# Expert-weight casts spread over more of the expert stage, constants filled by GpSimd, row maxima spread, and the residual add without a per-token subtraction

### Which function is being tuned?

```python
# x: (8, 2048, 1024) float32; 16 heads of 64; attention in chunks of 512 with the chunk before
x = x + layernorm(attention(layernorm(x)) @ w_out)
#   attention: causal inside the chunk, all of the previous chunk, softmax over both
t = rmsnorm(layernorm(x)) * norm_scale
logits = t @ gate_w + gate_b                 # 8 experts, the best 2 of a token, softmax over the 2
h = swiglu(t @ mlp1_w[e] + mlp1_b[e])        # 1024 -> 2 x 2048, clamped at 7
y = sum over the token's 2 experts of w_e * (h @ mlp2_w[e] + mlp2_b[e])
x = x + layernorm(layernorm(x) + y)
```

### What does the change do?

`QE` is now 8 (casts of half the size, eight to an expert). 52 of the 64 are issued in the first part, with the scatters of the routing lists after 24, 38, 48 and 52 of them, and one in each of blocks 2 to 13. An expert from 6 on in a block from 6 to 13 is gathered from the float32 weights, cast on the way, by three gathers more per slice; these three are issued for every slice of those blocks and move nothing where they do not apply, as the bf16 gather moves nothing where they do. The fills of `qaug`, `kaug` and `vbuf` are done by GpSimd, behind the issues of the weight loads and ahead of the first cast; the first 128 columns of the Q and K weights come in a DMA of their own. SyncE loads its parameters after the fifth tile of x instead of the second, and clears the routing list later. The eight row maxima of a step are 0.1 step apart instead of 0.08. The residual add uses one instruction on unshifted data, so that x1 keeps a constant per token, whose negative (`onm`) goes into the bias of the last normalization.

```diff
@@ -24,10 +24,10 @@
 SB_END = 229344
-QE = 4
-QT = 24
-QB = [2, 1, 2, 1, 1, 1]
-assert QT + sum(QB) == QE * E
+QE = 8
+QT = 52
+EC = QT // QE
+WC = EC - 4 + QE * E - QT
 EPS, ALPHA, LIMIT, NEG = 1e-5, 1.702, 7.0, -1.0e30
@@ -112,10 +112,10 @@
             for i in range(8):
-                add(g + 0.02 + 0.08 * i, "q", g, i)
-            add(g + 0.68, "shift", g)
-            add(g + 0.74, "shiftT", g)
-            add(g + 0.76, "shiftcopy", g)
+                add(g + 0.02 + 0.1 * i, "q", g, i)
+            add(g + 0.82, "shift", g)
+            add(g + 0.91, "shiftT", g)
+            add(g + 0.94, "shiftcopy", g)
         if g > 1:
@@ -372,12 +375,17 @@
                             in_=x_d[tt * 128:(tt + 1) * 128, :]).then_inc(xl_in[j % 2], 16)
-                if tt == 1:
+                if tt == 4:
                     sp_params(e)
...
+                    e.wait_ge(aug_ok, 1)
+                    for i in range(2):
+                        e.dma_start(out=ids_d[:, :].rearrange("(i p r) w -> i p (r w)", i=2, p=64)[i],
+                                    in_=qaug[64:128, :].bitcast(I32)).then_inc(idz_st, 16)
                     e.wait_ge(idz_st, 32)
@@ -406,7 +414,7 @@
                 if a[0] == 0:
-                    e.wait_ge(wbf_st[0], 64)
+                    e.wait_ge(wbf_st[0], 16 * QE)
                     e.wait_ge(kp_mm, C * KC)
@@ -436,12 +444,7 @@
         e.dma_start(out=gbt[:, :], in_=gb_d[:, :]).then_inc(par_in, 16)
-        e.wait_ge(const_ok, 1)
         e.dma_start(out=nsb[:, :], in_=ns_d[0:1, :].broadcast_to([128, D])).then_inc(par_in, 16)
-        for i in range(2):
-            e.dma_start(out=ids_d[:, :].rearrange("(i p r) w -> i p (r w)", i=2, p=64)[i],
-                        in_=qaug[64:128, :].bitcast(I32)).then_inc(idz_st, 16)
@@ -466,22 +469,29 @@
         vdst = wvb[:, :].rearrange("p (k m) -> p k m", k=KC)
-        for h in range(2):
+        for h, parts in enumerate(([(0, 128), (128, 512)], [(512, 1024)])):
             e.dma_start(out=vdst[:, :, h * 512:(h + 1) * 512],
                         in_=wsrc[:, :, 2 * D + h * 512:2 * D + (h + 1) * 512]).then_inc(wv_in[h], 16)
-            for m in (0, D):
-                e.dma_start(out=wdst[:, :, m + h * 512:m + (h + 1) * 512],
-                            in_=wsrc[:, :, m + h * 512:m + (h + 1) * 512]).then_inc(wqk_in[h], 16)
+            for i, (m0, m1) in enumerate(parts):
+                for m in (0, D):
+                    e.dma_start(out=wdst[:, :, m + m0:m + m1],
+                                in_=wsrc[:, :, m + m0:m + m1]).then_inc(wqk_in[2 * h + i], 16)
         e.dma_start(out=woutb[:, :].rearrange("p (k m) -> p k m", k=KC),
...
+        e.drain()
+        e.memset(qaug[64:128, :], 0.0).then_inc(aug_ok, 1)
+        e.memset(kaug[64:128, :], 0.0)
+        e.drain()
+        e.memset(kaug[64:66, :], 1.0).then_inc(aug_ok, 1)
+        e.drain()
+        for i in range(2):
+            e.memset(vbuf[i][:, :].rearrange("p (u w) -> p u w", w=192)[:, :, 64:128], 1.0).then_inc(aug_ok, 1)
         for q in range(QT):
-            if q == 12:
-                pool_scatter(e, 0)
-            if q == 18:
-                pool_scatter(e, 1)
-            if q == 23:
-                pool_scatter(e, 2)
+            for c, q0 in enumerate((24, 38, 48)):
+                if q == q0:
+                    pool_scatter(e, c)
             pool_cast(e, q)
@@ -518,8 +528,23 @@
+    def w_count(b):
+        return 16 * (b - 1) + 48 * min(max(b - EC, 0), WC - EC)
+    def pool_f32(e, b, j, wpk3, f_last):
+        e.wait_ge(w_in[j], w_count(b) + 16)
+        for t in range(3):
+            e.indirect_dma_start(
+                out=wsl[j][:, t * 2048:(t + 1) * 2048], out_offset=None, in_=wpk3,
+                in_offset=bass.IndirectOffsetOnAxis(ap=fidx[:, b * NP + j:b * NP + j + 1], axis=0),
+                element_offset=t * 2048, bounds_check=f_last, oob_is_err=False).then_inc(w_in[j], 16)
     def pool_moe(e):
-        w_last, b2_last = e.to_reg(E * NP * 128 - 1), e.to_reg(E - 1)
+        w_last, f_last, b2_last = e.to_reg(E * NP * 128 - 1), e.to_reg(3 * E * NP * 128 - 1), e.to_reg(E - 1)
+        wpk3 = wpk_d[:, :].rearrange("r (t w) -> (r t) w", w=2048)
         e.wait_ge(id_st, 128 * C)
@@ -538,16 +563,26 @@
                 pool_x(e, b + 1)
-            if 1 <= b < E:
-                e.wait_ge(wbf_st[b], 64)
+            known = EC if EC <= b < WC else min(b + 1, E)
+            if 1 <= b < EC:
+                e.wait_ge(wbf_st[b], 16 * QE)
+            if b == WC:
+                for i in range(EC, E):
+                    e.wait_ge(wbf_st[i], 16 * QE)
             for j in range(NP if b >= 1 else 0):
...
                 e.indirect_dma_start(
-                    out=wsl[j][:, :], out_offset=None, in_=wbf_d[0:min(b + 1, E) * NP * 128, :],
+                    out=wsl[j][:, :], out_offset=None, in_=wbf_d[0:known * NP * 128, :],
                     in_offset=bass.IndirectOffsetOnAxis(ap=widx[:, b * NP + j:b * NP + j + 1], axis=0),
                     bounds_check=w_last, oob_is_err=False).then_inc(w_in[j], 16)
-            for q in range(QT + sum(QB[:b]), QT + sum(QB[:b + 1])):
-                pool_cast(e, q)
+                if EC <= b < WC and j >= 2:
+                    pool_f32(e, b, j - 2, wpk3, f_last)
+            if EC <= b < WC:
+                pool_f32(e, b, NP - 2, wpk3, f_last)
+                pool_f32(e, b, NP - 1, wpk3, f_last)
+            if EC - 4 <= b < WC:
+                pool_cast(e, QT + b - (EC - 4))
             if b >= 1:
@@ -575,13 +610,8 @@
         e.tensor_scalar(cle[:, :], cle[:, :], 0.0, None, OP.is_ge)
-        e.memset(qaug[64:128, :], 0.0)
-        e.memset(kaug[64:128, :], 0.0)
-        for i in range(2):
-            e.memset(vbuf[i][:, :].rearrange("p (u w) -> p u w", w=192)[:, :, 64:128], 1.0)
         e.drain()
         e.tensor_copy(idb[:, :], idf[:, :])
-        e.memset(kaug[64:66, :], 1.0)
         e.drain().then_inc(const_ok, 1)
@@ -667,10 +697,9 @@
                 e.wait_ge(oinv, tt + 1)
-                e.tensor_scalar(t, t, ost[:, 12:13], ost[:, 15:16], OP.subtract, OP.mult)
                 e.wait_ge(xr_in[j % 2], 16 * (tt // 2 + 1))
-                e.drain()
-                e.tensor_tensor(x, x, t, OP.add).then_inc(x1_ok, 1)
+                e.scalar_tensor_tensor(onm[:, tt:tt + 1], ost[:, 12:13], -1.0, ost[:, 15:16], OP.mult, OP.mult)
+                e.scalar_tensor_tensor(x, t, ost[:, 15:16], x, OP.mult, OP.add).then_inc(x1_ok, 1)
             elif what == "rstat":
@@ -799,21 +828,37 @@ def dve_tables(e): (core)
+        e.tensor_scalar(s["late"], cblk[:, :], float(WC), None, OP.is_lt)
+        e.tensor_scalar(s["ef"], s["ebf"], float(EC), None, OP.is_ge)
...
+        e.tensor_tensor(s["ef"], s["ef"], s["late"], OP.mult)
...
+        e.tensor_scalar(s["sf"], s["ef"], -1.0, 1.0, OP.mult, OP.add)
+        e.tensor_tensor(s["sb"], s["ef"], s["skp"], OP.max)
+        e.tensor_tensor(s["sf"], s["sf"], s["skp"], OP.max)
...
+        e.scalar_tensor_tensor(s["fr"], s["ebf"], float(NP * 128), s["sf"], OP.mult, OP.add)
...
+        e.tensor_scalar(s["fif"], s["fif"], 3.0, None, OP.mult)
+        e.tensor_copy(fidx[:, :], s["fif"]).then_inc(idx_ok, 1)
@@ -951,8 +996,6 @@
                     e.wait_ge(k_mm, KCUM[g - NQ + 1])
-                if g == 0:
-                    e.wait_ge(const_ok, 1)
                 for hh in range(2):
@@ -1052,7 +1095,7 @@
         e.drain()
-        e.activation(fmr[:, tt:tt + 1], fmr[:, tt:tt + 1], AF.Copy, scale=frr[:, tt:tt + 1])
+        e.activation(fmr[:, tt:tt + 1], fmr[:, tt:tt + 1], AF.Identity, scale=frr[:, tt:tt + 1], bias=onm[:, tt:tt + 1])
         e.drain()
@@ -1078,7 +1121,7 @@
                         e.wait_ge(t1f_ok, 4 * c + 4)
-                        e.wait_ge(wqk_in[hp // 4], 32)
+                        e.wait_ge(wqk_in[0 if hp == 0 else 1 + hp // 4], 32)
                     last[0] = (qp_ok if what == "qp" else kp_ok, g + 1)
@@ -1177,6 +1220,8 @@
                 if n == 0:
+                    if g == 0:
+                        e.wait_ge(aug_ok, 4)
                     e.wait_ge(shr_in[g % 2], 32 * (g // 2 + 1))
@@ -1242,7 +1287,7 @@
         else:
-            e.wait_ge(w_in[j], 16 * b)
+            e.wait_ge(w_in[j], w_count(b + 1))
...
             nb = b if j == 0 else b + 1
```

More of the change, by code:

```diff
@@ L253, in build_nc @@
     xss = sb("xss", [128, NT], F32)
+    onm = sb("onm", [128, NT], F32)
     lg = sb("lg", [128, 4 * E], F32)
@@ L302, in build_nc @@
     b1all = at("b1all", [128, NB * 2 * HC], F32, zb + 53248)
+    fidx = at("fidx", [128, NB * NP], I32, zb + 56192)
     r = zb + 32768
@@ L307, in build_nc @@
                  ("bc8", NB * E), ("ebf", NB), ("oeb", NB * E), ("obb", NB * E), ("bb", NB), ("ib", NB),
-                 ("kk", NB), ("skp", NB), ("sb", NB), ("wr", NB), ("wif", NB * NP), ("b2f", NB), ("b1f", NB), ("dd", NT), ("va", NT),
+                 ("kk", NB), ("skp", NB), ("late", NB), ("ef", NB), ("sb", NB), ("sf", NB),
```

(24 more changed lines are left out.)

### What did one profiled run look like?

The page is one execution under the profiler, slowest core; times in us unless marked ns, Lnnn a source line. Parts: engine busy times, 40 slices in busy tenths (PEclk is TensorE's granted clock), DMA queues, the critical chain, the costliest instruction groups (busy, mean ns, idle before and its releaser), DMA issues.

```text
span 2205.7 us, 33101 instructions; the slowest of 8 cores (2148.2 to 2205.7 us)
## 1 busy us (share of the span) xinstructions
PE 1697.6 (77%) x11026; PEld 1054.8 (48%) x11184; DVE 1074.7 (49%) x1922; ACT 647.6 (29%) x1343; POOL 384.4 (17%) x408
## 2 busy tenths in 40 slices
PE   0677788778887887627882879999999999999800
PEld 0233234323432333325562657777777777777600
DVE  6444666566555654423331334444444444444478
ACT  0144454445444545302110111111111111111144
POOL 2000000020002000131220222223222322322041
PEclk9898998799889987858996989999999999999955
DMA  9999999949994996969797979441951135110195
GB/s 177 149 114 124 131 128 149 132 74 127 139 120 71 129 141 159 202 203 119 139 245 105 266 145 341 172 127 60 346 190 40 51 144 155 50 39 20 40 310 193
DMA packets 91875, 317.99 MB, mean 144 GB/s; under 512 B 26976, under 2 KB 34368, under 8 KB 80448
## 3 DMA queue, kind: packets, MB, share of 16 engines
q0 software_dynamic: 71808, 231.27, 58.8%
q1 hardware_dynamic: 19904, 84.59, 11.4%
HBM read 574.89 MB, written 147.06 MB: 327 GB/s over the span
## 4 chain that ended last, share of the span: by engine, by line
PE 58%; DVE 11%; DVEq 7%; issue 7%; DMA 7%; another core or an unknown queue 5%; ACT 3%; ACTq 1%; POOL 1%; POOLq 0%; SPq 0%
PE psT L1260 13%; PE psO L1260 12%; PE psP L1273 6%; PE psS L1273 6%; DMA wsl<-wbf,widx 5%; DVE mxv L628 3%; PE psP L1084 3%; PE psS L1162 3%; PE psT L1183 3%; PE psO L1202 2%; PE psP L1096 2%; PE psS L1163 2%; PE psS L1165 2%; PE psP L1134 2%
## 5 line engine op out<-in xcount | busy, mean ns | idle before, releaser
L1260 PE MATMUL psT<-xfm,wsl 128*128 128x256 bf16 x2944 | 361.8, 277 | 96.8 <-DMA wsl<-wbf,widx 94.1
L862 DVE TENSOR_SCALAR tl<-psO,b1all 128x256 f32<-128x256 f32 x368 | 161.2, 480 | 547.0 <-PE psO L1260 463.4
L1015 ACT ACTIVATE su<-psT,b1all 128x256 f32<-128x256 f32 x368 | 154.5, 471 | 831.3 <-PE psT L1260 738.4
L1260 PEld LDWEIGHTS psT<-xfm,wsl 128*128 128x128 bf16 x2944 | 290.8, 99 | 170.6 <-issue 100.6
L1260 PE MATMUL psO<-xfm,wsl 128*128 128x256 bf16 x2944 | 356.4, 274 | 1.5 <-issue 1.3
L628 DVE TENSOR_REDUCE mxv<-psS 128x1 f32<-128x768 f32 (+7 forms) x256 | 228.2, 891 | 263.8 <-PE psS L1165 254.6
L984 ACT ACTIVATE attnT<-psT 128x512 bf16<-128x512 f32 x448 | 221.0, 506 | 334.7 <-PE psT L1186 144.3
L1260 PEld LDWEIGHTS psO<-xfm,wsl 128*128 128x128 bf16 x2944 | 290.0, 99 | 38.9 <-issue 2.9
L545 POOL DMA_INDIRECT wsl<-wbf,widx x176 | 175.2, 995 | 712.0 <-PE psP L1273 652.2
L1273 PE MATMUL psP<-wsl,hb 128*128 128x512 bf16 x735 | 218.7, 379 | 0.1
L1273 PE MATMUL psS<-wsl,hb 128*128 128x512 bf16 x644 | 199.0, 379 | 10.3 <-DVE hb L868 5.5
(11 more groups left out here) (194 smaller groups left out, 1713.7 us busy)
## 6 DMA issues: line engine op xcount, KB each, us to landing
wbf<-wpk POOLq DMA_DIRECT2D x32, 3072.0 KB, 152.4
ys<-ysb SPq DMA_DIRECT2D x23, 1024.0 KB
wsl<-wbf SPq DMA_DIRECT2D x8, 1536.0 KB, 10.2
xln<-x SPq DMA_DIRECT2D x16, 512.0 KB, 14.2
xre<-x SPq DMA_DIRECT2D x16, 512.0 KB, 15.0
x<-xre SPq DMA_DIRECT2D x16, 512.0 KB, 12.8
x1b<-x SPq DMA_DIRECT2D x16, 512.0 KB, 8.2
y<-x1b SPq DMA_DIRECT2D x16, 512.0 KB, 3.8
```

The lines of the kernel that those rows point to most:

```text
L862: e.tensor_scalar(l[:, hc * B:(hc + 1) * B], psL[sl][:, hc * B:(hc + 1) * B], b1all[:, c:c + 1], LIMIT, OP.add, OP.min)
L1015: a = e.activation(su[n % 2][:, hc * B:(hc + 1) * B], psG[sl][:, hc * B:(hc + 1) * B], AF.Silu, bias=b1all[:, c:c + 1], scale=ALPHA)
L1260: mm = e.matmul(ps[sl][:, hc * B:(hc + 1) * B], wsl[j][:, off + kc * 256 + hc * 128:off + kc * 256 + (hc + 1) * 128], xfm[b % 2][:, kc * B ...
```

### How long did it take before?

| | |
|---|---|
| time, median of 3 runs | 2226.37 us (2214.95 to 2238.51) |
| profiled execution, its own time | 2207.23 us |
| its span (core 4, the slowest) | 2205.7 us |
| span of the other cores | 2148.2 to 2204.1 us |
| TensorE busy, share of the span | 1697.6 us, 77% |
| VectorE busy, ScalarE busy, GpSimd busy | 1074.7, 647.6, 384.4 us |
| TensorE at scores waiting for VectorE's row maximum (110 to 930 us) | 59.8 us in 68 waits |
| TensorE busy from 1000 to 1330 us (windows) | 234.8 of 330 us |
| GpSimd idle between two gathers issued in a row (timeline) | 0.30 us |
| DMA queue of GpSimd, share of 16 engines | 58.8% |

### What did the forecast say?

Three stages have different limits: TensorE's waits at the start, the casts in the attention part, TensorE's slice waits and GpSimd's issues in the expert stage. 2226 - 35 - 94 + 30 = 2127, stated as 2130 us, range 2085 to 2185.

### Did it help?

The kernel now needs 4.6% more time.

| | before | changed |
|---|---|---|
| time, median | 2238.51 us (5 runs, 2214.95 to 2370.03) | 2331.24 us (5 runs, 2299.94 to 2392.31) |
| ratio to the kernel before | | 1.0455, 95% interval 1.04 to 1.051 |
| profiled execution, its own time | 2207.23 us | 2313.95 us |
| span of core 4 (the slowest in both) | 2205.7 us | 2312.4 us |
| spans of cores 0 to 3 | 2156.9 to 2204.1 us | 2198.0 to 2219.5 us |

The change made the kernel 4.5% slower. In the profiled execution cores 0 to 3 changed by -5 to +41 us, and cores 4 to 7 lost 84 to 119 us each. In some executions one die (cores 0 to 3 or cores 4 to 7) runs at a lower clock than the other whatever the kernel; the ratios leave these out, and where a kernel has only such a record, the text names the cores that it reads.

The account below looks back on a forecast made before the run.

Parts of the forecast that it names:

- The start: first projections 27 us earlier: Kernel start: with fills on GpSimd and parameters loaded later, norms start when x lands, first projections some 27 us earlier.
- The attention part 35 us shorter: Whole attention part: 35 us off, since the casts set a limit there and only about 80 us of DMA time is free.
- The 94 us of waiting for slices go away: Expert stage before 1330 us: half casts, one to a block, remove nearly all of TensorE's 94 us idle for slices.
- The extra gathers give back 30 us: Blocks 6 to 13: 24 more gathers put GpSimd 6 us over per block, eight times, less slack: 30 us lost.
- The strongest way to the other side, 2250 us: Rival: cast backlog delays last scatter 40 us, GpSimd issues stretch eight blocks 15 us each, ending at 2250 us; slower: 0.04.

### Why was the prediction wrong?

I forecast 2130 us, and the changed kernel took 2331.24 us, 4.5% more than before. The main cause is the 24 extra gathers in each of the expert blocks 6 to 13. They made those eight blocks last 540 us in place of 349 us on the slowest core; with these gathers alone left out, the blocks took 351 us and the kernel 2153.14 us, 3% less than before.

- *The start: first projections 27 us earlier.* Right in direction and mechanism: the first value projection came at 28.9 us in place of 64.6 us. Less of it was left later on. GpSimd's drain stood 64 us for the landing of the weight loads ahead of it, the fills ended at 102.7 us, and the first transposed scores, which need them, came 11.2 us earlier (103.0 against 114.2 us). The first scatter came 22.7 us and the third 27.3 us earlier. With semaphores in place of the drains the fills ran from 10.4 to 39.6 us, but stretched VectorE's normalization of a tile from 0.81 to 9.93 us beside them, so that nothing was gained at the start.
- *The attention part 35 us shorter.* Wrong in sign: TensorE's first transpose of the expert stage came 15 us later. I had counted the casts against free DMA time over the whole part. What counted was the stretch from the third scatter to the last one, 118 us in place of 77 us. Four half casts are issued there and load the DMA engines (share 0.89 from 860 to 980 us, and 0.64 with these casts moved away): VectorE waited 46.2 us for the x of the last tiles. With these four casts moved into the expert blocks the last scatter came 35 us earlier, and that wait fell to 20.4 us.
- *The 94 us of waiting for slices go away.* Right. Blocks 1 to 5 fell from 330 to 224 us, and in the kernel without float32 gathers TensorE waited 5.9 us for slices in blocks 6 to 13.
- *The extra gathers give back 30 us.* This is the step that failed, and it decides the sign: on the slowest core they cost 191 us. The sum was GpSimd's 37 issues, 48 us a block, and 2 us of waiting behind the cast, so 6 us over TensorE's 44 us, eight times, less 18 us of slack. The issues were right: with no cast in the way, on a core without gaps, the blocks took 50.3 us. The slack was about right too: GpSimd made up 19 us on core 0, where block 14 took 23 us in place of 42 us, and 11 to 14 us on cores 1 to 3. Two things were not.
  - The wait behind the cast was too small. With a cast in each block the same blocks took 57.7 us on core 0, 7.4 us more than without, because each float32 gather waits for its slot's bf16 gather to land, and a cast, which took 10 to 17 us to land there, is ahead of it in the queue. On cores 0 to 3, where TensorE waited for the gathers and had no gaps, blocks 6 to 14 lasted 89 to 110 us longer than before.
  - TensorE itself was left out of the sum. On cores 4 to 7 its instructions came with gaps, 47 to 109 us on a core, and its granted clock in blocks 6 to 13 fell from 1.00 to 0.84 on core 4. There the loss of 192 us is 86 us of gaps, 71 us more busy time for the same matmuls, 24.5 us of waits for gathers and 9 us more of waits for VectorE. Core 5, as slow, has no wait for a gather at all. That the extra gathers bring this about is shown, since it goes with them and stays when they read bf16 and move nothing; by what path is not known.
- *The strongest way to the other side, 2250 us.* Its stretch of 15 us for each of the eight blocks was right for cores 0 to 3 (12 to 16 us). The slowest cores lost 23 to 24 us a block, by the gaps and the clock that it did not have. Its late scatter was 14 us, not 40 us. The chance of 4% for a slower kernel was far too low, since GpSimd's own sum of issues already stood above TensorE's block.

Of the rest of the change: TensorE's waits for the row maximum at the two score matmuls were 66.4 us before and 58.2 us after, so the wider spacing brought little there; the shorter residual add was not tried by itself.

### What carries over to other kernels?

A gather that moves nothing costs its issuing engine as much as one that moves a slice (0.998 us and 0.3 us to the next), so work kept for a rare case is paid in every case. Before a few us a block are subtracted as slack, compare the issuing engine's whole sum per block with the block of the engine that bounds it: once it is above (48 against 43 us), the loss recurs in every block, and every wait on the issuing engine's path adds to it. Being below is not enough either: with 8 extra gathers a block (27 us of issues) TensorE still had 36 to 59 us of gaps on four cores. Look at the gaps and the granted clock of the slowest core, and not only at the waits between engines. DMA time that is free on average over a part says nothing of its last tiles: look for what else is in flight there.

### What did the runs show of the hardware?

- A drain on GpSimd waited for the DMAs that GpSimd had issued: a load issued at 9.9 us landed 64.4 us later, and the fill behind the drain began at 74.8 us. With semaphores in place of the drains it began at 10.4 us.
- A long fill on GpSimd held up a VectorE instruction: `t1tm`, 0.81 us elsewhere, took 9.93 us beside a fill of 10.34 us and 6.13 us beside one of 10.71 us, and ended 0.5 us after each. VectorE's norm statistics (0.69 us) were not stretched.
- More gathers on GpSimd came with gaps in TensorE's instruction stream on the four cores of one die, and not on the other: 47 to 110 us a core from 1003 to 2090 us with 24 extra gathers a block, 36 to 59 us with 8, at most 22 us without. It was the die of cores 4 to 7 in the record of the changed kernel and that of cores 0 to 3 in that of the kernel whose extra gathers read bf16 and are all out of bounds, which ran on another chip than the kernel with 8 extra gathers. During the gaps the DMA engines were nearly idle (share 0.05 from 1326 to 1332 us, core 4). What holds the instructions back was not found. The Trainium skill ("Runtime: NRT & Kernel Launch", section "Instruction fetch mechanics") says that a sequencer fetches its instructions in blocks of 16 KiB over a DMA queue of its own and that this is mostly hidden. The trace of the changed kernel agrees with the size (3 packets, 0.05 MB, in 65 us); whether a late fetch makes the gaps, no run here shows.
- Gaps and waits cost TensorE clock as well. In blocks 6 to 13 the mean granted clock was 1.00 before and 0.84 (core 4), 0.85 (core 5) and 0.90 (core 0) with the extra gathers. On core 4 a matmul had 284 ns of busy time in the 170 us at half clock and 134 ns in the rest.
- A gather behind a cast in GpSimd's queue lands late: for the landing of the first bf16 gather behind it, GpSimd waited 7.8 to 12.7 us in blocks 6 to 9 of core 4, and 2.6 us in a block without a cast. The Trainium skill ("DMA: Bandwidth & Descriptors", section "Two DMAs through the same engine are not ordered") says that descriptors of one queue on one engine start in order, and the longer waits agree with that.
